# One block for the load, the scan layer, and the queries, keys and values of the first cross-attention

**Profile.** The page is one execution under the profiler, slowest core; times in us unless marked ns, Lnnn a source line. Parts: engine busy times, 40 slices in busy tenths (PEclk is TensorE's granted clock), DMA queues, the critical chain, the costliest instruction groups (busy, mean ns, idle before and its releaser), DMA issues. The chain is left out here.

```text
span 3566.1 us, 64390 instructions
## 1 busy us (share of the span) xinstructions
PE 3074.4 (86%) x20932; PEld 2310.3 (65%) x20932; DVE 2387.9 (67%) x4303; ACT 1973.7 (55%) x4239; POOL 451.3 (13%) x560
## 2 busy tenths in 40 slices
PE   3459999999368868976589999999999999999995
PEld 1333333333135534543579999999989999999995
DVE  5458888888147656654367777777767767777775
ACT  3236777777247635652255655655656555555653
POOL 0230000000023313310021010110101101111100
PEclk8779999999679988898689999999999999999997
DMA  0262111121400000000100000000000000000000
GB/s 15 76 235 53 49 49 49 48 50 33 26 16 1 0 22 1 0 6 3 43 10 0 10 0 10 1 0 10 0 11 1 0 10 0 1 0 1 1 0 14
DMA packets 149005, 76.21 MB, mean 21 GB/s; under 512 B 101026, under 2 KB 139580, under 8 KB 148860
## 3 DMA queue, kind: packets, MB, share of 16 engines
q1 hardware_dynamic: 148860, 74.36, 8.2%
HBM read 52.77 MB, written 21.17 MB: 21 GB/s over the span
## 5 line engine op out<-in xcount | busy, mean ns | idle before, releaser
L892 DVE TENSOR_TENSOR L_xattn_heads_plo<-banks,L_xattn_heads_phi 128x512 fp32r<-128x512 f32 (+1 forms) x1024 | 555.1, 584 | 325.5 <-ACT L_xattn_heads_phi L829 325.4
L829 ACT ACTIVATE L_xattn_heads_phi<-banks 128x512 fp32r<-128x512 f32 (+1 forms) x1024 | 471.5, 520 | 278.2 <-PE banks L723 277.8
L905 DVE TENSOR_REDUCE L_xattn_heads_peak<-banks 128x1 f32<-128x1024 f32 (+1 forms) x512 | 482.5, 982 | 102.6 <-PE banks L705 102.6
L1498 DVE TENSOR_REDUCE L_xattn_heads_peaks<-banks 128x1 f32<-128x802 f32 x512 | 493.0, 988 | 86.6 <-PE banks L1365 82.9
L1479 ACT ACTIVATE L_xattn_heads_probsT<-banks 128x512 f32<-128x512 f32 (+1 forms) x832 | 433.7, 599 | 171.5 <-PE banks L1414 171.5
L748 PE MATMUL banks<-L_xattn_heads_phi,L_xattn_heads_khi 128*128 128x256 f32 (+1 forms) x1664 | 509.0, 306 | 0.0
L853 ACT ACTIVATE L_xattn_heads_probs<-banks,L_xattn_heads_shift 128x1024 f32<-128x1024 f32 (+1 forms) x512 | 472.9, 936 | 35.2 <-DVE L_xattn_heads_shift L913 34.4
L723 PE MATMUL banks<-ident,L_xattn_heads_probs 128*128 128x128 f32 (+1 forms) x3328 | 476.0, 275 | 2.8 <-DVE L_xattn_heads_plo L892 2.8
L750 PE MATMUL banks<-L_xattn_heads_phi,L_xattn_heads_klo 128*128 128x256 f32 (+1 forms) x1664 | 468.4, 281 | 0.0
L749 PE MATMUL banks<-L_xattn_heads_plo,L_xattn_heads_khi 128*128 128x256 f32 (+1 forms) x1664 | 467.9, 281 | 0.0
L703 PE MATMUL banks<-L_xattn_heads_chi,L_xattn_heads_qhi 128*128 128x512 f32 (+1 forms) x1024 | 366.4, 358 | 19.2 <-DVE L_xattn_heads_clo L898 11.2
(11 more groups left out here) (375 smaller groups left out, 4653.8 us busy)
## 6 DMA issues: line engine op xcount, KB each, us to landing
L_xattn_keys<-L_xattn_kv_parts SPq DMA_DIRECT2D x24, 400.2 KB, 5.4
L_xattn_kstack<-L_xattn_keys SPq DMA_DIRECT2D x64, 150.1 KB
L_xattn_values<-L_xattn_kv_values SPq DMA_DIRECT2D x8, 936.0 KB, 7.0
L_xattn_values<-L_xattn_values SPq DMA_DIRECT2D x32, 234.0 KB
L_xattn_kstack<-L_xattn_keys SPq DMA_DIRECT2D x64, 100.1 KB
L_xattn_context_raw<-in_ctx_dram SPq DMA_DIRECT2D x8, 768.0 KB
L_xattn_heads_raw<-in_ctx_dram SPq DMA_DIRECT2D x8, 768.0 KB
L_xattn_kstack<-L_xattn_keys SPq DMA_DIRECT2D x64, 50.0 KB
```

The lines of the kernel that those rows point to most:

```text
L829: act.activation(turned_into(phi, k, q, j), turned_group(turned[j], j), ACT.Copy)\
L892: dve.tensor_tensor(turned_into(plo, k, q, j), turned_group(turned[j], j), turned_into(phi, k, q, j), ALU.subtract).then_inc(plo_ready, 1)
L905: ins = dve.tensor_reduce(peak[:, q, i:i + 1], score[:, c0:c1], AX.X, ALU.max)
L1498: dve.tensor_reduce(peaks[parity][:, 2 * q + i, c % 2:c % 2 + 1], half[c % 2][:, :, 0:WINDOW_KEYS], AX.XY, ALU.max).then_inc(chunk_taken, 1)
```

**Timings so far.**

| what | value |
|---|---|
| median of 3 timed executions | 3566.59 us (3562.88 to 3567.06) |
| profiled execution, its time | 3567.82 us |
| profiled execution, span of the trace | 3566.1 us |
| granted TensorE clock, mean of the span | 0.928 of full speed |
| busy PE / DVE / ACT / POOL | 86% / 67% / 55% / 13% of the span |
| DMA | 76.21 MB, mean 21 GB/s |

**Reference program.**

```python
x = x + _L0_attn_ref(_layernorm(x), ...)
x = x + _L0_xattn_ref(_layernorm(x), ctx_1024, ctx_1024, ...)
...
# _L0_attn_ref
xz = xn @ W_in
xb, z = jnp.split(xz, 2, axis=-1)
xc = conv(xb, conv_w) + conv_b
x_act = jax.nn.silu(xc)
delta = jax.nn.softplus(x_act @ W_xp @ W_dt + b_dt)
Bm = x_act @ W_Bg @ W_Bp
Cm = x_act @ W_Cg @ W_Cp
dA = jnp.exp(delta * A)
dBx = delta * Bm * x_act
...
# h = dA * h + dBx over the 256 tokens of a batch
y = Cm * hs.transpose(1, 0, 2)
gated = (y + x_act * D_skip) * jax.nn.silu(z)
return gated @ W_out + x
# _L0_xattn_ref
qh = split_heads(q @ w_q + b_q)
kh = split_heads(k @ w_k + b_k)
vh = split_heads(v @ w_v + b_v)
```

**Patch.** load_stage, scan_stage, narrow_queries and narrow_keys go, and one function, front, does their work in one block. On each engine the eight batches of keys and values stand at fixed places between the steps of the scan and the query chain. The chain has PSUM banks 0 to 3 and the batches have banks 4 to 7 (the gate product z borrows the latter once); ctxT has one buffer where there were two, and the keys are taken from PSUM in four pieces where there were two. Of the split, the high part moves from VectorE to ScalarE (round_keys), and the first subtraction from GpSimd to VectorE, where it is done in place; GpSimd is left with fills and masks. The loads of the first four heads are issued at the end of the block, after the last store, and no longer two batches before it. The functions that go stand in full above; of front, loads, buffers, semaphores and the steps of the chain that are word for word as before are left out.

```diff
@@ in narrow_cross_stage @@
         quads = QuadBuffers(so, qd, kd, vd, dh)
-        with ExitStack() as keys_ctx:
-            context = ContextRing(Stage(nc, keys_ctx, g.sems, name + "_context"))
-            narrow_queries(nc, g, d, name, qd, scale, context)
-            narrow_keys(nc, g, d, name, kd, vd, dh, quads, context)
+        front(nc, g, d, name, qd, kd, vd, dh, scale, quads)
         heads_out = so.sb("heads_out", [P, TILES, P])
         narrow_heads(nc, g, name, quads, heads_out, dh)
         reshuffled_output(nc, g, name, heads_out, d[name + "_w_0"], d[name + "_b_v"], dh)
@@ in place of load_stage, scan_stage, narrow_queries and narrow_keys @@
+def front(nc, g, d, name, qd, kd, vd, dh, scale, quads):
...
+        ctxT = s.sb("ctxT", [P, KEYS])
+        parts = [s.sb(f"parts{i}", [P, 3, KEYS], BF16) for i in range(PARTS_HELD)]
+        values = [s.sb(f"values{i}", [P, KT, HEADS, dh + 1]) for i in range(2)]
...
+        chain = ps[:, 0:tokens]
...
+        def bank(i):
+            return ps[:, (4 + i) * BANK:(5 + i) * BANK]
...
         def _(sp):
+            sp.dma_start(g.x[:, :, :], d["x"].rearrange("b (t p) c -> p (b t) c", p=P)).then_inc(x_loaded, 16)
...
+            for b in range(B):
+                k = b % PARTS_HELD
+                if b + 2 < B:
+                    sp.wait_ge(ctx_transposed, (b + 1) * G)
+                    context.load(sp, d, b + 2)
+                sp.wait_ge(value_taken, (b + 1) * G)
+                sp.dma_start(vd[b], values[b % 2][:, :, :, :].rearrange("p t h e -> p (t h e)"))\
+                    .then_inc(v_stored[b % 2], 16)
+                for i, ready in enumerate((high_ready, middle_ready, parts_ready)):
+                    sp.wait_ge(ready, b + 1)
+                    sp.dma_start(kd[i, b], parts[k][:, i, :]).then_inc(k_stored[k], 16)
             for i in range(3):
+                sp.wait_ge(q_parts_ready, i + 1)
+                sp.dma_start(qd[i].rearrange("b p n -> p b n"), q_parts[:, i, :].rearrange("p (b n) -> p b n", b=B))\
+                    .then_inc(q_stored, 16)
+            for k in range(2):
+                sp.wait_ge(v_stored[k], 16 * B // 2)
+            for k in range(PARTS_HELD):
+                sp.wait_ge(k_stored[k], 3 * 16 * B // PARTS_HELD)
+            sp.wait_ge(q_stored, 3 * 16)
+            sp.wait_ge(quads.cleared, 2 * QUADS + 1)
+            quads.load(sp, 0, 0)
...
         def _(pool):
...
+            pool.memset(quads.zeros[:, :, :, :], 0.0).then_inc(quads.cleared, 1)
+            for j in range(QUADS):
+                quads.clear(pool, j)
...
         def _(dve):
...
+            def split(b):
+                high, middle, rest_of = (parts[b % PARTS_HELD][:, i, :] for i in range(3))
+                k = keys[b % 2][:, :]
+                dve.wait_ge(high_ready, b + 1)
+                order.done(dve.tensor_tensor(k, k, high, ALU.subtract))
+                dve.tensor_copy(middle, k).then_inc(middle_ready, 1)
+                dve.wait_ge(middle_ready, b + 1)
+                dve.tensor_tensor(rest_of, k, middle, ALU.subtract).then_inc(parts_ready, 1)
+            dve.wait_ge(x_loaded, 16)
+            norm_vector(dve, order, g.x[:, :, :], tiles(h0), tiles(sq), st, steps, 1)
+            norm_vector(dve, order, tiles(h0), tiles(hn), tiles(sq), st, steps, 2)
             dve.sem_inc(hn_ready, 1)
+            order.done(dve.tensor_tensor(g.x[:, :, :], g.x[:, :, :], tiles(h0), ALU.add))
+            split(0)
+            split(1)
+            dve.wait_ge(xb_ready, 1)
...
+            split(2)
+            dve.wait_ge(v_product, 1)
+            dve.tensor_scalar(v[:, :], chain, b_dt, None, ALU.add).then_inc(v_ready, 1)
+            split(3)
+            dve.wait_ge(e_ready, 1)
...
+            dve.wait_ge(delta_ready, 1)
+            dve.wait_ge(bm_product, 1)
+            dve.tensor_tensor(e[:, :], v[:, :], chain, ALU.mult).then_inc(bm_taken, 1)
+            dve.wait_ge(bm_taken, 1)
+            order.done(dve.tensor_tensor(e[:, :], e[:, :], xa[:, :], ALU.mult))
+            split(4)
+            dve.wait_ge(dA_ready, 1)
...
+            dve.wait_ge(zs_ready, 1)
+            dve.tensor_tensor(u[:, :], u[:, :], zs[:, :], ALU.mult).then_inc(gated_ready, 1)
+            split(5)
+            dve.wait_ge(out_product, 1)
+            order.done(dve.tensor_tensor(g.x[:, :, :], g.x[:, :, :], chain.rearrange("p (t c) -> p t c", c=P), ALU.add))
+            norm_vector(dve, order, g.x[:, :, :], tiles(hq), tiles(sq), st, steps, 3)
+            dve.sem_inc(hq_ready, 1)
+            dve.wait_ge(q_loaded, Q_LOADS * 16)
             order.done(dve.tensor_tensor(g.x[:, :, :], g.x[:, :, :],
                                          b0_rows[:, :].unsqueeze(1).to_broadcast([P, TILES, P]), ALU.add))
+            split(6)
+            split(7)
             dve.wait_ge(q_product, 1)
...
         def _(act):
...
+            def copy_context(b):
+                for i, (t0, n) in enumerate(GROUPS):
+                    w = min(n * P, KEYS - t0 * P)
+                    act.wait_ge(ctx_transposed, b * G + i + 1)
+                    act.activation(ctxT[:, t0 * P:t0 * P + w], bank(i)[:, 0:w], ACT.Copy).then_inc(ctx_copied, 1)
+            def take_keys(b):
+                wait(act, parts_ready, b - 1)
+                k = keys[b % 2]
+                for i, (c, w) in enumerate(SPLIT):
+                    act.wait_ge(key_product, b * G + i + 1)
+                    act.activation(k[:, c:c + w], bank(i)[:, 0:w], ACT.Identity, bias=bk[:, 0:1])\
+                        .then_inc(key_taken, 1)
+            def round_keys(b):
+                act.wait_ge(key_taken, (b + 1) * G)
+                wait(act, k_stored[b % PARTS_HELD], 3 * 16 * (b // PARTS_HELD))
+                act.activation(parts[b % PARTS_HELD][:, 0, :], keys[b % 2][:, :], ACT.Copy).then_inc(high_ready, 1)
+            def take_values(b):
+                wait(act, v_stored[b % 2], 16 * (b // 2))
+                for i, (t0, n) in enumerate(GROUPS):
+                    rows = P if t0 < whole else TAIL
+                    act.wait_ge(value_product, b * G + i + 1)
+                    act.activation(values[b % 2][0:rows, t0:t0 + n, :, 0:dh],
+                                   bank(i)[0:rows, 0:n * P].rearrange("p (t h e) -> p t h e", h=HEADS, e=dh), ACT.Copy)\
+                        .then_inc(value_taken, 1)
+            act.wait_ge(kv_loaded, KV_LOADS * 16)
+            order_weights(act, wk, wk_raw, wk_ordered)
+            copy_context(0)
+            norm_scalar(act, tiles(h0), tiles(sq), st, steps, 1)
+            take_keys(0)
+            round_keys(0)
+            norm_scalar(act, tiles(hn), tiles(sq), st, steps, 2)
+            act.wait_ge(ones_made, 2)
+            take_values(0)
+            copy_context(1)
+            act.wait_ge(loaded, 16 * SCAN_LOADS)
             act.wait_ge(hn_transposed, 1)
+            act.activation(hT[:, :], chain, ACT.Identity, bias=beta, scale=gamma).then_inc(hT_ready, 1)
+            take_keys(1)
+            round_keys(1)
+            take_values(1)
+            act.wait_ge(z_ready, 1)
+            act.activation(zs[:, :], ps[:, tokens:2 * tokens], ACT.Silu).then_inc(zs_ready, 1)
+            copy_context(2)
+            act.wait_ge(xc_ready, 1)
+            act.activation(xa[:, :], xc[:, :], ACT.Silu).then_inc(xa_ready, 1)
+            take_keys(2)
+            round_keys(2)
+            act.wait_ge(low_product, 1)
+            act.activation(low[:, :], chain[0:112, :], ACT.Copy).then_inc(low_ready, 1)
+            take_values(2)
+            copy_context(3)
+            act.wait_ge(v_ready, 1)
+            order.done(act.activation(e[:, :], v[:, :], ACT.Abs))
+            act.activation(e[:, :], e[:, :], ACT.Exp, scale=-1.0).then_inc(e_ready, 1)
+            take_keys(3)
+            round_keys(3)
+            act.wait_ge(e_ready, 1)
+            act.activation(u[:, :], e[:, :], ACT.Ln, bias=1.0).then_inc(log_ready, 1)
+            take_values(3)
+            copy_context(4)
+            act.wait_ge(delta_ready, 1)
+            act.activation(dA[:, :], v[:, :], ACT.Exp, scale=A).then_inc(dA_ready, 1)
+            take_keys(4)
+            round_keys(4)
+            take_values(4)
+            act.wait_ge(q_loaded, Q_LOADS * 16)
+            order_weights(act, wq, wq_raw, wq_ordered)
+            for b in (5, 6):
+                copy_context(b)
+                take_keys(b)
+                round_keys(b)
+                take_values(b)
+            copy_context(7)
+            norm_scalar(act, tiles(hq), tiles(sq), st, steps, 3)
+            take_keys(7)
+            round_keys(7)
+            take_values(7)
+            act.wait_ge(hq_transposed, 1)
+            act.activation(hT[:, :], chain, ACT.Copy).then_inc(hqT_ready, 1)
         def _(pe):
+            def transposes(b):
+                pe.wait_ge(context.loaded[b % 2], 32 * (b // 2 + 1))
+                if b == 2:
+                    pe.wait_ge(zs_ready, 1)
```

(272 more changed lines are left out.)

311 lines of the change are left out of this document (19 added, 292 removed).

**Forecast.** VectorE bounds the new block: about 121 us of work from 8 us, plus 45 us of waits and an uncovered tail, starts the attention at about 196 us, 60 us earlier less a few, giving 3509 us (3487 to 3532).

**Effect.** New time over old: 0.985, so faster.

The changed kernel takes 3513.18 us (median of 4, 3504.81 to 3517.32) against 3566.52 us before (median of 4): ratio 0.985, 95% interval 0.9829 to 0.987. The forecast was 3509 us, 3487 to 3532 us. The profiled execution has a span of 3514.2 us.

A forecast was written before the change was run, and what follows sets the result against it.

The forecast's parts named there:

- VectorE carries the most in the new block, with 121 us of work: Block before the attention: VectorE is the busiest engine, needing about 121 us, for a floor of 129 us.
- 45 us in which VectorE waits for the other engines: New block, fixed order followed: an estimated 45 us of VectorE waits, last query part at about 174 us.
- The two others that it named: VectorE waits in the chain: the first square behind the first context, and the conv's products; no separate sizes given.
- the start, forecast at 196 us: Attention's first matmul: at about 196 us in place of 256.2 us.
- A tail of some 22 us of stores and loads that nothing covers: After the last query part: last query store some 7 us, issue of first heads' loads 9.6 us, landing some 5 us.
- Nothing behind the attention's start changes: Everything after the attention's first matmul: held to be untouched by the change, so no time gained or lost there.
- What the forecast held to be the strongest way to a slower time: One set of four banks blocks ScalarE: eight batches at 15 us added wait, 120 us, time 3625 us; slower 0.04.
- 60 us of gain: Attention's start: 60 us earlier than before the change, less a few us.
- what a count misses: Allowance on the attention's earlier start: a few us taken off for what the hand count misses.

**Why the prediction was right, and where it was right by luck.**

The cause of the gain: the scan's chain left every engine idle for a third of its time or more (VectorE, the busiest, was busy for 62.6 us of its 101), and the eight batches of keys and values, which don't depend on it, now fill these gaps. The attention starts at 187.1 us in place of 256.2 us. That the overlap does most of it is shown: with the same block and the same instructions, but all batches behind the chain, the attention started at 236.2 us, 49 us later, and the kernel took 3565 us, 52 us more than the changed kernel and 0.12% less than the kernel before (interval 0 to 0.24%), where the changed kernel takes 1.5% less. The other 20 us of the earlier start came with the single block and the new shares of the engines, which no run separates; alone they brought next to nothing, since 17 to 18 us are lost behind the attention's start in that kernel as in the changed one.

Point by point:

- *VectorE carries the most in the new block, with 121 us of work.* Right. Its record shows 133.6 us up to the last of the three parts of the queries, of which 12.5 us are the blocked scaling: 121.1 us. The split takes 1.83 + 1.00 + 1.83 us, as reckoned; the subtraction that took 4.73 us beside GpSimd's takes 1.83 us.
- *45 us in which VectorE waits for the other engines.* Too many: this term was mis-sized. The last query part ends at 167.8 us, not 174. From the start at 7.4 us that is 160.4 us, less 133.6 us of record: 26.8 us of idle time. 17.8 us of it are waits for the high part of a batch's keys from ScalarE, four times, a kind that the forecast had named:

```profile
DVE front_keys L1010 <- ACT front_parts L1104: 17.8, 4, 8.7
```

  (the waits up to 205 us of the changed kernel: engine and line, who is waited for, us in total, times, longest). The two others that it named didn't come: VectorE goes on without a gap at 24.74 us, where the first square was to wait behind the first context, and at 54.28 us, at the conv's product. With GpSimd's fills of the next point moved away, the first of these took 2.9 us.
- *What was missed at the start:* 12.5 us in which VectorE's first short scaling couldn't run while GpSimd filled the attention's buffers without a pause. The one block let these fills, which stood beside the old key stage, fall upon the chain's first steps. With the fills moved the scaling took 0.17 us and the attention started 8.4 us earlier. Without that miss the start, forecast at 196 us, would have come 17 us before its forecast (178.75 us) and not 9.
- *A tail of some 22 us of stores and loads that nothing covers, from the last query part to the attention.* Nearly right: 19.3 us from the last query part (167.8) to the attention (187.1), the issue of the 13 loads 9.6 us of it (171.20 to 180.81), as before the change.
- *Nothing behind the attention's start changes.* This step failed. Of a lead of 69.1 us, 52 arrive. 8.6 us go in the attention's loop, 1.7 us at each of five returns, because ScalarE's longer program moved the loop's code: with 64 idle instructions ahead of it the loop took 610.1 us, as before the change, in place of 618.9 us. 5.3 us go in the local layer, which took 671.7 us before and 677.0, 676.2, 673.4 and 677.4 us in the four profiles of kernels with the new block; in its first 230 us the granted clock was 0.85 before and 0.82, 0.83, 0.85 and 0.81 in these four, so the layer is longer where the clock was lower, and part of this looks like the run and not the kernel; that was not tried. From the causal layer to the last norm it is 3.2 us (1875.7 to 1878.9 us), and 3.2 to 3.5 us in the other three; its cause was not tried and stays open.
- *What the forecast held to be the strongest way to a slower time,* ScalarE blocked by the single set of banks until the chain waits 15 us more per batch, did not come: the longest wait of VectorE for ScalarE was 8.7 us, and the sum 17.8 us for all batches.

So the mechanism was forecast rightly, but that the time came out so close, 3513 us against 3509, is partly luck: two misses have opposite signs. The attention started 9 us earlier than forecast (187 against 196 us), and about 17 us were lost behind it that the sum held at zero. Together they make the kernel some 8 us slower than 60 us of gain would, of which the forecast had allowed 2 to 3 us for what a count misses.

**What to carry to other kernels.**

Two strands of work that don't need each other's results are worth a common block where each of them leaves the engines idle: count the busiest engine's work, add the waits of the fixed order, and test the result by keeping the block and undoing the order. When stages are joined, look at what GpSimd now does at the moment at which the chain begins; a fill that cost nothing beside one stage can hold VectorE for its whole length in another. And compare the steps of untouched loops too: a longer program ahead of a loop, which only moves its code, can change what each return costs.

**What the runs showed of the hardware.**

GpSimd's fills held back a scaling of 16 columns for 12.68 us, through several fills in a row and not only through one, while a reduction over 128x2048 elements ran beside them in its usual 2.29 us. The Trainium skill, page "SBUF — State Buffer", section "Who interferes with whom", has it that a copy, cast or scaling of VectorE in a two-port mode shares a port pair with GpSimd as an exclusive lock, that a reduction never does, and that a two-input operation does so only against a GpSimd instruction that reads. The trace agrees on the first two: the scaling waited, the reduction didn't. It agrees on the third as well: before the change the two-input subtraction took 4.73 us beside a subtraction of GpSimd and 1.83 us without, and 4.73 us whether a fill of GpSimd followed while it still ran (from 169.61 us) or none did (from 201.67 us). Timeline of the kernel before:

```profile
168.76 3.90 POOL L1200 TENSOR_TENSOR L_xattn_kv_rest<-L_xattn_kv_keys,L_xattn_kv_parts 128x1601 f32<-128x1601 f32 x1 [1.28 <-DVE L_xattn_kv_parts L1211]
169.61 4.73 DVE L1221 TENSOR_TENSOR L_xattn_kv_parts<-L_xattn_kv_rest,L_xattn_kv_parts 128x1601 bf16<-128x1601 f32 x1
172.59 0.95 POOL L1022 MEMSET L_xattn_qstack<- 128x1024 bf16 x1
...
200.82 3.90 POOL L1200 TENSOR_TENSOR L_xattn_kv_rest<-L_xattn_kv_keys,L_xattn_kv_parts 128x1601 f32<-128x1601 f32 x1 [2.83 <-DVE L_xattn_kv_parts L1211]
201.67 4.73 DVE L1221 TENSOR_TENSOR L_xattn_kv_parts<-L_xattn_kv_rest,L_xattn_kv_parts 128x1601 bf16<-128x1601 f32 x1
```

By the same section of the Trainium skill, the other engine waits for the instruction that holds the lock; here VectorE waited from 9.68 us to the end of the whole row at 22.33 us.

The attention's loop lost 1.7 us at each of five returns, and an instruction queue carried 25 packets and 0.21 MB more (90 against 65 packets, 0.74 against 0.53 MB) than with ScalarE's code 64 instructions further on. The Trainium skill, page "Advanced Engine Details and Errata", section "ISA Cache", gives engines other than TensorE 32 KB in two lines of 256 instructions. No run here shows the lines themselves; the trace agrees in so far as moving the loop's code by 64 instructions, with nothing else of the loop changed, took the loss away (618.9 to 610.1 us from the first to the last copy of a mixed result).
